# Twelve identity products on TensorE ahead of the first transposes of a four-layer transformer kernel

## The diff under test

Between the wait for the identity and the first transposes TensorE is given twelve products of the identity (float32, 128 x 128) with itself. They write to columns 0 to 127 of PSUM bank 7, which the first scores overwrite later; nothing reads them.

```diff
 FIRST_CHUNKS = (0, 2, 1, 3)
+WARM_UP = 12
...
         pe.wait_ge(ident_loaded, 16)
+        for _ in range(WARM_UP):
+            nc.tensor.matmul(bank[:, 7, 0:P], ident[:, :], ident[:, :], start=True, stop=True)
         turn(0)
         turn(1)
         pe.wait_ge(w_qk_loaded, 16)
```

## The computation

```python
def reference(x, attn_a weights, attn_b weights, ffn weights):   # x: (8, 1024, 256) float32
    x = x + attn_a(layernorm(x))      # causal attention, 16 heads of 16; qkv = x @ W_qkv.T + b_qkv
    x = x + ffn(layernorm(x))         # FP4 (blocks of 16) quantised gate, up and down products, 704 wide
    x = x + attn_b(layernorm(x))      # rotary; local window of 128 and every 64th key, causal
    x = x + ffn(layernorm(x))         # the same FP4 weights
    return x
```

## Baseline

| | |
|---|---|
| time, median of 3 runs (lowest to highest) | 528.39 us (526.42 to 565.4) |
| the profiled execution: its own time | 527.23 us |
| its span, slowest core (of 515.6 to 525.5 us) | 525.5 us |
| TensorE busy (matmul) | 445.8 us, 85% |
| VectorE busy | 361.7 us, 69% |
| ScalarE busy | 228.0 us, 43% |
| GpSimd busy | 182.7 us, 35% |
| share of the chain that ended last | TensorE 58%, VectorE 16%, issue 9% |
| mean granted TensorE clock of the slowest core | 0.905 |

### Profiler output for the unedited kernel

How to read it: one execution, slowest core, us unless ns; L and a number is a source line. 1 busy time by engine, 2 the same in 40 slices (tenths; PEclk the granted TensorE clock), 3 DMA queues, 4 the chain that set the end, 5 groups by cost and what they waited for, 6 DMA issues and landing times.

```text
span 525.5 us, 8757 instructions; the slowest of 8 cores (515.6 to 525.5 us)
## 1 busy us (share of the span) xinstructions
PE 445.8 (85%) x3296; PEld 262.8 (50%) x3296; DVE 361.7 (69%) x745; ACT 228.0 (43%) x439; POOL 182.7 (35%) x230
## 2 busy tenths in 40 slices
PE   1999999997997989799969920789999968889976
PEld 1553324433334446577756520665665435567755
DVE  4249888999897676998753650764673273999770
ACT  3530345775574753434332450024467742243330
POOL 1950101247436142442121572004355731343210
PEclk9995979999798899999988975777999987999997
DMA  7357550202003011000000245574000000000000
GB/s 194 108 160 179 148 124 1 58 1 57 3 1 114 4 66 55 0 1 1 2 0 0 71 145 170 148 183 118 6 5 3 1 0 1 1 2 20 16 16 31
DMA packets 20476, 29.07 MB, mean 55 GB/s; under 512 B 4994, under 2 KB 16898, under 8 KB 19538
## 3 DMA queue, kind: packets, MB, share of 16 engines
q1 hardware_dynamic: 17928, 25.93, 18.2%
q10 hardware_dynamic: 2506, 2.57, 2.0%
HBM read 20.14 MB, written 6.59 MB: 51 GB/s over the span
## 4 chain that ended last, share of the span: by engine, by line
PE 58%; DVE 16%; issue 9%; SPq 6%; POOL 4%; DMA 3%; ACT 3%; POOLq 0%; ACTq 0%
PE bank L1139 18%; PE bank L1595 11%; PE bank L1963 8%; DVE aA_nmax L1077 5%; PE bank L2033 5%; SPq L1390 4%; PE bank L693 3%; PE bank L499 3%; PE bank L1992 2%; PE bank L702 1%; PE bank L515 1%; PE bank L2022 1%; POOL fB_hq L1804 1%; PE bank L1976 1%; DMA x_sb<-x 1%
## 5 line engine op out<-in xcount | busy, mean ns | idle before, releaser
L1139 PE MATMUL bank<-qk_qk 99*128 99x512 bf16 (+7 forms) x384 | 96.3, 362 | 8.1 <-DVE aA_nmax L1077 3.7
L1118 ACT ACTIVATE aA_prob<-bank 128x512 f32<-128x512 f32 (+1 forms) x152 | 76.8, 583 | 59.6 <-PE bank L1139 59.1
L1077 DVE TENSOR_REDUCE aA_nmax<-bank 128x1 f32<-128x512 f32 (+3 forms) x152 | 89.9, 651 | 9.3 <-PE bank L1139 9.1
L1139 PEld LDWEIGHTS bank<-qk_qk 96*128 96x128 bf16 (+1 forms) x384 | 35.1, 102 | 68.2 <-DVE aA_nmax L1077 31.7
L1058 POOL TENSOR_SCALAR_AFFINE_SELECT aA_prob<-aA_prob 128x512 f32<-128x512 f32 x32 | 26.0, 827 | 74.8 <-ACT aA_prob L1118 74.8
L1595 PE MATMUL bank<-qk_qk 96*32 96x160 bf16 (+9 forms) x784 | 47.4, 259 | 2.3 <-issue 1.5
L1139 PE MATMUL bank<-aA_prob,vq 128*32 128x512 f32 (+3 forms) x384 | 41.2, 505 | 1.8 <-POOL aA_prob L1058 1.8
L1557 ACT ACTIVATE aB_prob<-bank 128x512 f32<-128x512 f32 (+1 forms) x64 | 33.5, 575 | 21.2 <-PE bank L1595 20.7
L1595 PEld LDWEIGHTS bank<-qk_qk 96*32 96x32 bf16 (+3 forms) x784 | 28.5, 107 | 23.0 <-issue 12.4
L1595 PE MATMUL bank<-masks,ident_b 128*32 128x192 bf16 (+4 forms) x196 | 18.5, 291 | 25.1 <-DMA qk_qk<-parts_B 25.1
L1444 POOL TENSOR_SCALAR_AFFINE_SELECT aB_prob<-aB_prob 128x512 f32<-128x512 f32 x32 | 20.4, 639 | 39.6 <-ACT aB_prob L1557 39.6
(11 more groups left out here) (216 smaller groups left out, 901.0 us busy)
## 6 DMA issues: line engine op xcount, KB each, us to landing
qk_qk<-parts_B SPq DMA_DIRECT2D x48, 128.0 KB, 2.8
qk_qk<-parts_A SPq DMA_DIRECT2D x36, 128.0 KB, 3.2
parts_B<-pB_part SPq DMA_DIRECT2D x12, 256.0 KB, 2.4
qk_qk<-pA_part SPq DMA_DIRECT2D x24, 64.0 KB, 2.0
parts_A<-pA_part SPq DMA_DIRECT2D x4, 384.0 KB, 4.1
pB_tab<-rope_d SPq DMA_DIRECT2D x1, 1536.0 KB, 7.2
x_sb<-x SPq DMA_DIRECT2D x4, 256.0 KB, 6.3
out<-x_sb SPq DMA_DIRECT2D x8, 128.0 KB, 1.7
```

Source lines behind the costliest of these rows:

```text
L1077: nc.vector.tensor_reduce(dst, src, AX.X, ALU.max, negate=True).then_inc(s["m_taken"], 1)
L1118: nc.scalar.activation(dst, src, ACT.Exp, scale=SCALE).then_inc(s["e_taken"], 1)
L1139: return nc.tensor.matmul(out, lhsT, rhs, start=start, stop=True, skip_group_check=True)
```

## Forecast, written ahead of the run

Only input was taken to bound the start, then a chain through a first slow TensorE to 36.9 us. Savings of 2.2 and 0.5 us, less 0.3 us overrun, gave 528.4 - 2.4 = 526.0 us, between 522.5 and 529.5.

## Measured

Slower: a run takes 1.2% more time than it did.

| | before | after |
|---|---|---|
| time, median of 6 runs (lowest to highest) | 528.01 us (526.42 to 565.4) | 535.02 us (531.09 to 537.14) |
| ratio to before, 95% interval | | 1.0121 (1.0085 to 1.0156) |
| the profiled execution, its span on the slowest core | 525.5 us | 529.9 us |
| mean span of the eight cores | 521.1 us | 526.7 us |
| instructions of TensorE in the trace (matmuls and weight loads) | 3296 + 3296 | 3320 + 3320 |

The change made the kernel 1.2% slower, about 6.4 us (0.0121 x 528).

A forecast was written before the change was run, and what follows sets the result against it.

The forecast's parts named there:

- The products fit into the wait: Before the first transposes: 24 records from about 4.2 us end near 9.5 us, costing between nothing and half a microsecond.
- A warm TensorE saves 2.2 us: First scores take 6.87 us instead of 9.11 us; transposes ahead of them return about 0.5 us; together 2.7 us.
- the 2.4 us: Gain at the first scores, 2.7 us less 0.3 us for an overrun; most should reach the kernel's end.
- The strongest way to a slower kernel: Second scores: clock limit some 7 us earlier makes them 9.7 us, 2.8 us more; with nothing gained, 531.2 us.

## Afterwards

### Why the prediction was wrong

The main cause of the slowdown is the place of TensorE's later code, not the work of the products. Twelve products lengthen TensorE's stream by 47 instructions. That moves a 16 KB fetch of instructions from just behind the transfers that the second attention waits for into the wait for them, and the next one from behind the start of some small row transfers to ahead of it. With the 47 instructions alone, and no products, the kernel took 1.0155 times the kernel before (1.0116 to 1.0195); with them put just ahead of the second attention, 1.0137 (1.0098 to 1.0176); with the products and with padding that moves the second attention by 256 instructions, a whole fetch, 1.0029 (1.0006 to 1.0051). The change itself took 1.0121 (1.0085 to 1.0156).

- *The products fit into the wait and cost at most half a microsecond.* Right: 24 records from 4.35 to 9.84 us, and the transposes of the chain start at 9.84 us instead of 9.78 us. But the records stayed 0.21 us apart to the last on this core, so that TensorE became fast only in the transposes and not, as assumed, on the way.
- *A warm TensorE saves 2.2 us in the first scores and 0.5 us ahead of them.* Right in mechanism and size: 9.11 us became 7.11 us, and the scores started at 12.02 us instead of 12.57 us. In two kernels of the experiments, on whose clock no limit fell, an early row maximum of the first attention started at 35.8 us with the products (and padding behind) against 38.5 us with the 47 bare instructions, 2.7 us earlier.
- *Most of the 2.4 us reaches the end, as the values and maxima lie on one chain.* This step failed. Between the same two kernels the lead of 2.7 us was 0.9 us at the maxima near 60 us and 0.5 us at the end of the second projection (302.1 against 302.6 us). By the traces two things took it, which no run separates. TensorE went idle earlier, and its clock fell to the lower level (0.50) at 39.4 us instead of 42.8 us but came back only at 54.3 instead of 55.1 us (means of eight cores). And the chain passed from TensorE to the transfers: from 38 to 49 us it runs through SyncE's queue, the stored parts and the loading of row maxima before TensorE may go on, on the slowest core. For that loading TensorE waited 1.5 us with the products and 0.2 us with the bare instructions (means of eight cores). The chain with products and padding, 11 to 59 us:

```profile
11.52 7.10 PE bank L694 x16
...
22.95 6.88 PE bank L694 x16
...
38.30 3.45 DMA parts_A<-pA_part
...
46.83 2.44 DMA qk_qk<-aA_rows
...
49.40 8.73 PE bank L1142 x46
```

  At the end nothing is left that can be measured. In the change itself the lead was 1.4 us at that row maximum and 0.0 us at the end of the second projection. And products with padding took 1.0029 times the kernel before, padding alone 1.0026, and three wide products, without padding, 0.9998 (0.9967 to 1.0030).
- *The strongest way to a slower kernel is the limit on the granted clock, come early.* It did come early, at 19.3 to 24.1 us instead of 33.4 to 34.0 us, and made the second scores 8.27 us instead of 6.87 us: 9 to 14 us forward and not some 7, and it cost 1.4 us of the lead and not 2.8. But it explains no loss below the kernel before: the two kernels with 47 bare instructions never saw 0.81 and lost 1.4 to 1.6%. The Trainium skill, "TensorE: Matmul & The Clock Gate", Part 1, names a peak-current limiter that takes a die to 13/16 of the clock when three of its cores run dense matmuls; the 0.81 of the traces agrees with the level. But in the traces of the experiments, with all eight cores at much the same work, it was missing on all cores in four, and in the fifth it stood on two cores of one die alone.
- *What the prediction left out.* It put at nothing what 47 more instructions do to the code behind them, and looked for the effect within the first 45 us. The price came at 333 to 363 us, where VectorE fell from 0.1 to 4.6 us behind. Of these 4.5 us, 1.9 us are the longer wait for q and k (4.33 against 2.45 us, means of eight cores) and 1.2 us the longer stops near 350 us (2.1 against 0.9 us; the pause for the row transfers grows by 1.4 us, a short stop of 0.2 us behind it falls away). The pause grows because the row transfers take 7.4 us from first issue to last landing instead of 5.8 us; TensorE goes on 0.06 us behind that landing. The remaining 1.4 us go with the clock: it stood at 0.50 for 17.7 us between 331 and 372 us, against 13.2 us before.

The Trainium skill, "Runtime: NRT & Kernel Launch", section "Instruction fetch mechanics", says that an engine's instructions are refilled in blocks of 16 KiB, 256 instructions, by the sequencer's own DMA queue, and that crossing a block is mostly hidden. The trace agrees on the block (26 transfers, 0.43 MB, on queue 8, and 27 with 256 instructions more). On the hidden cost it agrees up to the second attention: with the 47 bare instructions at the start VectorE ended the second projection at 302.6 us, against 303.2 us before. In the second attention the same boundaries, 47 instructions on, go with a kernel that is 1.4 to 1.6% slower.

Open: that the fetch delays the transfers by taking a DMA engine's time is argued, not shown. The traces show that the fetch starts within the wait, 0.7 to 4.3 us ahead of its end, in the three kernels whose later code lies 47 instructions further on, and behind it in the four others (before, products with padding, padding alone, three wide products), and that the last landing is late, on six cores of eight, in those three alone; they do not name the engine that carried a packet. No shift but 11, 47 and 256 instructions was tried.

### What to carry to other kernels

Instructions added on an engine move all that it runs later within its fetches; a change of a few dozen instructions can cost over 1% far from where it acts, so compare the two traces by the same instruction's start, stage by stage, before blaming the change itself. A control of the same number of instructions that do nothing tells the two apart, and the same work in fewer instructions (here three products of 512 columns instead of twelve of 128) may leave the later stages where they were. A lead won early is only worth what the next waits on other queues and on the clock leave of it: here 2.7 us at 36 us were 0.5 us at 302 us.

### What the runs showed of the hardware that was not expected

- One instruction fetch of 16 KB (0.9 to 1.4 us on its queue) inside a wait goes with a wait of 4.2 to 4.3 us instead of 2.4 to 2.6 us, mostly through one or two landings that come 1.0 to 2.7 us behind the others. The next fetch, just ahead of three small row transfers, goes with 7.4 to 7.8 us from their first issue to their last landing instead of 5.4 to 5.8 us.
- 47 instructions that do nothing cost 7 to 8 us (0.0137 x 526 and 0.0155 x 526), and 256 of them, just ahead of the second attention, 1.4 us.
- The level 0.81 of the granted clock fell on all cores in both traces of the first comparison and on no core in the traces of four of the five experiments; in the fifth it fell on two cores.
